# Edge messages of a graph network as sums of outer products over strips of 32 edges

### What is the reference?

```python
def _L3_gnn_ref(n_feat, e_feat, src, dst, lin0_w, ...):
    out = jax.nn.relu(n_feat @ lin0_w.T + lin0_b)
    h = out
    eh = jax.nn.relu(e_feat @ en1_w.T + en1_b)
    w_e = (eh @ en2_w.T + en2_b).reshape(-1, D, D)
    for _ in range(STEPS):                      # 6
        msg = jnp.einsum('ei,eio->eo', out[src], w_e)
        agg = jax.ops.segment_sum(msg, dst, num_segments=n_nodes) + conv_bias
        m = jax.nn.relu(agg)
        h = _gru_cell(m, h, gru_wih, gru_whh, gru_bih, gru_bhh)
        out = h
    return out
```

### What was edited?

Edges are grouped by destination into 1,625 groups of 8 neighbouring nodes (125 rows by 13 groups of a row's 100 nodes), each padded to whole strips of 32 edges. Four strips make a quad of 128 edges; there are 2,064 quads in 86 blocks of 24, and every strip holds edges of one group only. A new phase `order_groups` finds the places, in place of `order` by destination; `order` for the source stays.

In a step the message of an edge is no longer made. For a strip, the gathered row of 32 features is spread over the 8 node slots (one-hot, `quad_hit`), which gives 256 columns, and one matmul contracts over the strip's 32 edges: `eh` transposed times spread row. The result (128 x 256) is the sum over the edges of each node of outer(`eh`, state). ScalarE and VectorE move it to SBUF. After six quads the second layer `en2` is applied to those sums: 32 matmuls, one for each input feature, with 32 output columns each, that accumulate in PSUM over four column strips. The bias part is a further small matmul per quad. `GroupSums` folds the four column strips, joins the strips of one group by a matrix of 0 and 1 made once (phase `seg`), stores running sums to `sub_sums`, and GpSimd picks the last row of each group by indirect DMA. The two sums by destination in layer 2 use the same strips (`dst_sum`, in place of `gather_sum`). The edge network stores `eh` with edges on partitions (`quad_eh`), and its matmuls contract over 32 rows instead of a zero-padded 128.

```diff
+SLOTS = 8
+SUB = 32
+D0 = -(-NB // SLOTS)
+SET = 6
+SETS = 4
+QB = SET * SETS
+NBLK = -(-((E + LO * D0 * (SUB - 1)) // SUB) // (4 * QB))
+NQ = NBLK * QB
+NSUB = NQ * 4
+SB = QB * 4
...
-        order("src", dst_bucket, dst_lo, by_dst, DR, start_d)
+        order_groups()
...
+            def fold(self, pe, n):
+                pe.wait_ge(self.rowed, n)
+                by_slot = self.pairs[:, :].rearrange("k (n s) -> k s n", s=SLOTS)
+                for k in range(SLOTS):
+                    ins = pe.matmul(self.p_fold[0:SB, k * D:(k + 1) * D], by_slot[:, k, :], self.one, start=True, stop=True)
+                ins.then_inc(self.folded, 1)
+            def join(self, pe, n):
+                pe.wait_ge(self.rowed, n + 1)
+                pe.wait_ge(self.seg_in, n * 16)
+                pe.wait_ge(self.totalled, n)
+                pe.matmul(self.p_join[0:SB, :], self.seg[:, 0:SB], self.rows[:, :], start=True, stop=False)
+                pe.matmul(self.p_join[0:SB, :], self.seg[:, SB:2 * SB], self.total[:, :],
+                          start=False, stop=True).then_inc(self.joined, 1)
...
+                PAIRS = SET * SUB
+                WIDE = D * SLOTS
...
+                outer = [ph.sb(f"outer{h}", [P, D, PAIRS]) for h in range(2)]
+                p_outer = [ph.ps(f"p_outer{r}", [P, 2 * 512]) for r in range(3)]
...
+                def half(t, x):
+                    of = p_outer[(2 * t + x) % 3][:, :].rearrange("p (c n) -> p c n", c=2)[:, :, 0:WIDE]
+                    return of.rearrange("p c (i s) -> p c i s", s=SLOTS)
+                def outer_of(k, j):
+                    return outer[k % 2][:, :, :].rearrange("p i (q c s) -> p q c i s", c=4, s=SLOTS)[:, j]
...
-                        def times(i, s, j):
-                        def matrices(i, s, j):
-                        def sum_up(i, s, j):
...
+                        def times(b, k, j):
+                            t = k * SET + j
+                            pe.wait_ge(spreads, b * QB + (t + 2))
                             if j == 0:
+                                pe.wait_ge(eh_in[k], b * 16 + 16)
+                            pe.wait_ge(dve_moved, b * QB + (t - 1 + DVE_MOVED))
+                            for x in range(2):
+                                pe.wait_ge(act_moved, b * (2 * QB) + (2 * t + x - 2 + ACT_MOVED))
+                                for c in range(2):
+                                    rows = slice((2 * x + c) * SUB, (2 * x + c + 1) * SUB)
+                                    ins = pe.matmul(p_outer[(2 * t + x) % 3][:, c * 512:c * 512 + WIDE], eh[k][rows, j, :],
+                                                    spread[t % RING][rows, :, :], start=True, stop=True)
+                                ins.then_inc(outers, 1)
...
+                        def mix(k, n):
+                            for c in range(4):
+                                ins = pe.matmul(p_pair[c * D:(c + 1) * D, 0:PAIRS], en2_i[:, 4 * n + c, :],
+                                                outer[k % 2][:, 4 * n + c, :], start=n == 0, stop=n == D // 4 - 1,
+                                                skip_group_check=True)
+                            return ins
+                        def bias(k, j0, j1):
+                            for j in range(j0, j1):
+                                c = j % 4
+                                ins = pe.matmul(p_pair[c * D:(c + 1) * D, j * SUB:(j + 1) * SUB], xg[k][:, j, D:2 * D],
+                                                mt[k][:, j, 1:MW], start=False, stop=False, skip_group_check=True)
+                            return ins
...
+                        def move(b, k, j):
+                            t = k * SET + j
                             if j == 0:
+                                act.wait_ge(mixed, b * SETS + (k - 1 + MIXED))
+                            act.wait_ge(outers, b * (2 * QB) + (2 * t + 1 + OUTERS))
+                            act.copy(outer_of(k, j)[:, 0:2], half(t, 0)).then_inc(act_moved, 1)
+                            act.wait_ge(outers, b * (2 * QB) + (2 * t + 2 + OUTERS))
+                            act.copy(outer_of(k, j)[:, 2], half(t, 1)[:, 0]).then_inc(act_moved, 1)
...
-                        def add(g, s, j):
-                        def reduce(g, s, j):
...
+                        def spread_out(b, k, j):
+                            t = k * SET + j
+                            if j == 0:
+                                dve.wait_ge(rows_in[k], b * (16 * SET) + 16 * SET)
+                            if t == 0:
+                                dve.wait_ge(hits, b + 2)
+                            dve.wait_ge(outers, b * (2 * QB) + (2 * (t + 1 - RING) + OUTERS))
+                            at = t * SLOTS
+                            dve.tensor_tensor(spread[t % RING][:, :, :],
+                                              xg[k][:, j, 0:D][:, :, None].broadcast_to([P, D, SLOTS]),
+                                              p_hit[:, at:at + SLOTS][:, None, :].broadcast_to([P, D, SLOTS]),
+                                              ALU.mult).then_inc(spreads, 1)
+                        def move(b, k, j):
+                            t = k * SET + j
+                            if j == 0:
+                                dve.wait_ge(mixed, b * SETS + (k - 1 + MIXED))
+                            dve.wait_ge(outers, b * (2 * QB) + (2 * t + 2 + OUTERS))
+                            dve.tensor_copy(outer_of(k, j)[:, 3], half(t, 1)[:, 1]).then_inc(dve_moved, 1)
...
```

More of the change, by code:

```diff
@@ L169, in _ @@
                     dve.tensor_copy(iota_b16[:, :], ramp[:, :])
+                    dve.tensor_copy(strict[:, :], before[:, :])
+                    dve.tensor_tensor(upto[:, :], before[:, :], ident[:, :], ALU.add)
+                    for c in range(5):
+                        dve.tensor_scalar(from_strip[:, c:c + 1], iota_p[:, :], float(c * SUB), None, ALU.is_ge)
+                    dve.tensor_scalar(last_one[:, :], iota_p[:, :], float(SB - 1), None, ALU.is_equal)
+                    dve.drain()
+                    dve.tensor_tensor(strip[:, :], from_strip[:, 0:4], from_strip[:, 1:5], ALU.subtract)
+                    dve.drain()
+                    dve.tensor_scalar(strip_less[:, :], strip[:, :], -1.0, None, ALU.add)
                     dve.memset(before[:, NB:P], 0.0)
@@ L318, in _ @@
                     pe.wait_ge(tiled, 1)
[L319 to L326, removed]
+                    pe.matmul(p_first[:, 0:1], before[0:NB, :], tiles_f[:, :], start=True, stop=False)
+                    pe.matmul(p_first[:, 0:1], spare[:, :], ones[0:1, 0:1], start=False, stop=True).then_inc(firsts, 1)
+                    pe.wait_ge(begun_s, 1)
+                    for c in range(4):
+                        ins = pe.matmul(p_row[c][0:1, 0:RW], ones[0:NB, 0:1], begun[0:NB, c * RW:(c + 1) * RW],
+                                        start=True, stop=True)
+                    ins.then_inc(rows_s, 1)
                 @block.vector
@@ L332, in _ @@
                     dve.memset(spare[:, NB:P], float(TILES))
-                    for k in range(2):
-                        dve.tensor_scalar(tiles_i[:, k:k + 1], total[k][:, :], float(P - 1), None, ALU.add)
+                    dve.tensor_scalar(tiles_i[:, :], total[:, :], float(P - 1), None, ALU.add)
                     dve.drain()
@@ L345, in _ @@
                     dve.wait_ge(ramp_s, 1)
[L346 to L354, removed]
+                    dve.tensor_scalar(begun[:, :], tile_no[:, :], first_t[:, :], None, ALU.is_ge).then_inc(begun_s, 1)
@@ new lines, in _ @@
+                    dve.wait_ge(rows_s, 1)
+                    for c in range(4):
+                        dve.tensor_scalar(off_s[:, c * RW:(c + 1) * RW], p_row[c][0:1, 0:RW], -1.0, float(D),
+                                          ALU.add, ALU.mult)
+            ph.end()
+        with Phase('groups') as ph:
+            n_f = ph.sb("n_f", [LO, D0])
+            n_i = ph.sb("n_i", [LO, D0], I32)
+            subs = ph.sb("subs", [LO, D0])
+            run = ph.sb("run", [LO, D0])
+            ahead = ph.sb("ahead", [LO, 1])
+            none = ph.sb("none", [LO, D0])
+            gap = ph.sb("gap", [LO, D0])
+            p_ahead = ph.ps("p_ahead", [P, 512])
+            run_ok, ahead_ok = ph.sem("run_ok"), ph.sem("ahead_ok")
+            FULL = NB // SLOTS * SLOTS
+            with nc.Block() as block:
+                @block.tensor
+                def _(pe):
+                    pe.wait_ge(run_ok, 1)
+                    pe.matmul(p_ahead[0:LO, 0:1], strict[0:LO, 0:LO], run[:, D0 - 1:D0],
+                              start=True, stop=True).then_inc(ahead_ok, 1)
+                @block.vector
+                def _(dve):
+                    dve.tensor_reduce(n_f[:, 0:D0 - 1], deg[:, 0:FULL].rearrange("l (d s) -> l d s", s=SLOTS), AX, ALU.add)
+                    dve.tensor_reduce(n_f[:, D0 - 1:D0], deg[:, FULL:NB][:, None, :], AX, ALU.add)
```

(147 more changed lines are left out.)

927 lines of the change are left out of this document (622 added, 305 removed).

### What does the profiler show before the change?

The page is one execution under the profiler, slowest core; times in us unless marked ns, Lnnn a source line. Parts: engine busy times, 40 slices in busy tenths (PEclk is TensorE's granted clock), DMA queues, the critical chain, the costliest instruction groups (busy, mean ns, idle before and its releaser), DMA issues. The chain is left out here.

```text
span 43279.0 us, 515794 instructions
## 1 busy us (share of the span) xinstructions
PE 29924.3 (69%) x99425; PEld 18224.7 (42%) x99426; DVE 28466.2 (66%) x63440; ACT 11334.4 (26%) x26426; POOL 31028.6 (72%) x31499
## 2 busy tenths in 40 slices
PE   5222234444474222269999999999999999999998
PEld 5332333334363222234444444444444444444444
DVE  7333322222263222269998998999899989998998
ACT  0000001111110000024444444444444444444443
POOL 1666655555504656678887887888788878887887
PEclk8555556655555555579999999999999999999999
DMA  1110012211120010011111111111111111111111
GB/s 46 41 41 23 20 40 61 62 28 21 24 74 18 12 12 12 12 35 45 45 45 43 45 45 43 45 45 45 43 45 45 45 43 45 45 45 43 45 45 42
DMA packets 1367356, 1682.92 MB, mean 39 GB/s; under 512 B 847196, under 2 KB 1012047, under 8 KB 1252303
## 3 DMA queue, kind: packets, MB, share of 16 engines
q1 hardware_dynamic: 664232, 1115.69, 8.0%
q0 software_dynamic: 669696, 495.09, 7.7%
q10 hardware_dynamic: 31680, 57.69, 0.4%
HBM read 1393.98 MB, written 274.47 MB: 39 GB/s over the span
## 5 line engine op out<-in xcount | busy, mean ns | idle before, releaser
L1703 PE MATMUL l3m_p_w<-en,l3m_hid 128*128 128x512 f32 x42240 | 21549.4, 634 | 1653.4 <-DVE l3m_prod L1769 974.9
L1753 DVE TENSOR_REDUCE l3m_xg<-l3m_prod 128x32 f32<-128x1024 f32 x10560 | 12815.9, 1214 | 65.5 <-issue 56.5
L1625 POOL DMA_INDIRECT l3m_xg<-wide_table,l3m_mt x10560 | 10369.7, 982 | 2384.6 <-issue 1970.5
L1634 POOL TENSOR_TENSOR l3m_prod<-l3m_rest,l3m_xg 128x384 f32<-128x384 f32 x10560 | 10676.4, 1011 | 1014.7 <-ACT l3m_rest L1680 835.4
L1703 PEld LDWEIGHTS l3m_p_w<-en,l3m_hid 128*128 128x128 f32 x42240 | 7440.8, 196 | 7339.9 <-issue 6029.0
L1680 ACT COPY l3m_rest<-l3m_p_w 128x384 f32<-128x384 f32 x10560 | 5061.2, 479 | 13554.6 <-PE l3m_p_w L1703 12551.6
L1765 DVE TENSOR_TENSOR l3m_prod<-l3m_p_w,l3m_xg 128x512 f32<-128x512 f32 x10560 | 7208.2, 683 | 1867.9 <-issue 1492.9
L1715 PEld LDWEIGHTS l3m_p_sum<-l3m_xg,l3m_apart 128*125 128x125 f32 x21120 | 4057.5, 192 | 5266.9 <-issue 3714.9
L1668 ACT ACTIVATE l3m_apart<-iota_lo,l3m_mt 128x125 f32<-128x125 f32 x10560 | 4241.0, 402 | 0.7 <-DMA l3m_mt<-dst_meta 0.6
L1715 PE MATMUL l3m_p_sum<-l3m_xg,l3m_apart 128*125 128x64 f32 x21120 | 3534.4, 250 | 22.9 <-DVE l3m_xg L1753 22.9
L857 POOL DMA_INDIRECT l2a_xg<-table,l2a_mt x1760 | 1680.3, 955 | 2446.4 <-DMA l2a_mt<-dst_meta 1896.9
(11 more groups left out here) (328 smaller groups left out, 22567.8 us busy)
## 6 DMA issues: line engine op xcount, KB each, us to landing
l3m_hid<-hid_t SPq DMA_DIRECT2D x660, 1024.0 KB
l3m_xg<-wide_table,l3m_mt POOLq DMA_INDIRECT x10560
hid_t<-l_hid SPq DMA_DIRECT2D x110, 1024.0 KB, 4.1
order_src_bk<-dst_bucket SPq DMA_DIRECT2D x52, 808.0 KB
order_dst_bk<-src_bucket SPq DMA_DIRECT2D x52, 808.0 KB
by_dst<-order_src_empty SPq DMA_DIRECT2D x28, 1071.0 KB, 24.4
l_rec<-by_dst SPq DMA_DIRECT2D x110, 272.0 KB, 3.7
l_xg<-table,l_mt POOLq DMA_INDIRECT x1760
```

The lines of the kernel that those rows point to most:

```text
L1625: pool.indirect_dma_start(xg[s][:, j, 0:2 * D], None, wide_table[:, :], bass.IndirectOffsetOnAxis(ap=mt[s][:, j, 0:1].bitcast(I32), axis=0 ...
L1634: pool.tensor_tensor(o_i(prod[j % RING][:, OWN:HD]), o_i(rest[j % RING][:, :]), state_of(s, j, REST), ALU.mult).then_inc(pooled, 1)
L1703: ins = pe.matmul(p_w[j % 2][:, c * 512:(c + 1) * 512], hid[s][:, j * P:(j + 1) * P], en2[:, c * 512:(c + 1) * 512], start=True, stop=True)
L1753: dve.tensor_reduce(xg[s][:, j, 2 * D:3 * D], o_i(prod[j % RING][:, :]), AX, ALU.add).then_inc(msgs, 1)
```

### What were the times without the change?

| | us |
|---|---|
| median of 3 runs (43266.50 to 43307.88) | 43291.39 |
| the profiled execution's own time | 43280.86 |
| its span | 43279.0 |
| PE busy | 29924.3 (69%) |
| DVE busy | 28466.2 (66%) |
| POOL busy | 31028.6 (72%) |
| ACT busy | 11334.4 (26%) |

### Did it help?

New time over old: 1.3591, so slower.

The kernel after the change takes 58843.64 us, the median of 8 runs (58816.68 to 58851.99), against 43297.38 us for the kernel before it in 8 runs. The ratio is 1.3591, with a 95% interval of 1.3576 to 1.3605: slower by 15.5 ms.

The account below looks back on a forecast made before the run. TensorE was taken to bound the message steps at 1.45 us a quad. Sum: 43.3 - 24.3 + 1.0 + 18.0 + 0.4 = 38.4 ms (old steps out; gates, quads, grouping in); predicted 38400 us, 35600 to 44500.

Parts of the forecast that it names:

- the forecast gain of 4.9 ms: Whole kernel: the predicted fall from 43.3 ms before the change to 38.4 ms after it.
- That spreading, moving and gathering allow 1.3 us a quad: Six message steps: VectorE's spreading and moving, ScalarE's moving (about 1.0 us) and GpSimd's gathers (1.27 us) allow 1.3 us a quad.
- That TensorE decides, at 1.45 us a quad: Six message steps: TensorE sets the pace; overlap on separate strips brings 4.1 us a quad to 1.45, 18.0 ms for 12384 quads.
- The rival: TensorE in the steps: one of two f32 passes hides; a quad takes 2.04 us or more, kernel about 45.7 ms; slower 0.20.
- Metadata in time: GpSimd in the steps: only gathers, at 1.27 us a quad; no time was set down for waiting on metadata.
- Setup at 0.4 ms: Outside the steps: the grouping of edges, its tables and the final pick add some 0.4 ms.
- the sums of layer 2 unchanged at 2.6 ms: Layer 2: the two smaller gathers, paced by GpSimd at 1.27 us, stay near 2.6 ms each.

### Why was the prediction wrong?

The prediction was 38.4 ms, with a range of 35.6 to 44.5 ms and a chance of 0.78 for faster. The kernel took 58.8 ms, 15.5 ms more than before.

The main cause: GpSimd's gathers, issued back to back, hold TensorE's results up. The old steps had a 1.0 us multiplication on GpSimd between gathers; the change took it away and left nothing but gathers. During a run of 18 of them, half a quad of outer products that began at 34916.50 us by its record reached its reader 17.5 us later. A useless multiplication of 128 columns after each gather, and nothing else, took the kernel from 58.8 to 49.4 ms. The second cause is one fetch in SyncE's queue that waits for the join of a block's sums, with the next block's metadata behind it: issued two sets later it brings 5.0 ms, to 53.8 ms. Both edits together give 44.7 ms, so 14.1 ms lie in these two. They made most of the loss, but the forecast gain of 4.9 ms had gone without them: at 44.7 ms the kernel is still 3.3% slower than before. It went in two other terms, TensorE's time for a block and the setup.

Step by step:

- **That spreading, moving and gathering allow 1.3 us a quad.** The sizes were right: VectorE's two parts take 411 and 424 ns, ScalarE's two 588 and 377 ns, a gather 943 ns and a gap of 0.30 us. The conclusion failed, and with it the prediction's forecast of 38.4 ms: it took GpSimd's gathers as an engine's time that runs beside the others, and they aren't. What they do to TensorE was a term put at nothing, and it measured 9.4 ms by spacing them and 12.1 ms by leaving them out. The gap had been read off layer 2, where TensorE waits for rows anyway (1942.0 us of such waits in its first sum), so that a hold-up would hardly show. The evidence was in the trace of the kernel before, in layer 1, where ScalarE sat idle for 23.96 us during such a run, and got four transposes 28.5 us after they had begun.
- **That TensorE decides, at 1.45 us a quad.** At full clock, with nothing in the way, quads follow each other at 1.50 us (outer products beginning at 34911.89 and 34913.39 us), and this includes two groups of mixing and the bias. The step was nearly right for a quad and left out what a block adds. With the gathers left out and the fetch later, a block takes 40.2 us, 1.68 us a quad; with spaced gathers 44.1 us, 1.84 us a quad, so some of that is still the gathers. The timeline without gathers names some of the rest: the fold of a block took 3.08 us in 16 small records, and in the 10 us around it the granted clock was 0.68, after 1.00 in the 20 us ahead of it. At 12384 quads, 1.84 us instead of 1.45 us is 4.8 ms, nearly all of the 4.9 ms that the change was to gain. With no gathers in the steps at all and the fetch later the kernel takes 42.7 ms in its one run, 1.4% less than before.
- **The rival, in which an f32 matmul runs in two passes and only one hides behind its neighbour on another strip (45.7 ms).** It gave the right sign for a reason that isn't there. Matmuls on separate strips overlap better than that: eight records of 256 columns took 0.71 us, where half of the 510 ns that a record of 512 columns costs when nothing overlaps makes 2.04 us, a factor of 2.9. The mixing's 16 records of 192 columns took 0.86 us against 3.06 us, a factor of 3.6. The Trainium skill, TensorE: Matmul & The Clock Gate, in "Part 3: Packing small matmuls — row/col tiling", reports 3.07 times for four row tiles of 32 rows; the trace agrees in size.
- **Metadata in time.** The prediction let GpSimd gather at 1.27 us a quad without a wait, which takes metadata to be there; it has no term for it. Two of the four sets of buffers were free in time. What held their fetch back was the wait of another fetch ahead of it in the same queue (4.4 ms of waiting in 10 ms). The term measured 5.0 ms.
- **Setup at 0.4 ms, and the sums of layer 2 unchanged at 2.6 ms.** Setup grew by about 2.4 ms (the first step begins at 21.3 ms instead of 18.8). From first to last gather, a sum of layer 2 takes 3.31 ms (14405.3 to 17714.4 us) instead of 2.65, layer 0 with its edge network 3.61 instead of 2.95, the sort by destination 2.81 instead of 2.44. The two sums together give 1.3 ms of it. In each there are 304 more gathers, 0.38 ms at 1.24 us, and in the second GpSimd waits for metadata for 0.82 ms instead of 0.50.

The sum with the measured terms: 38.4 predicted, 4.8 for a quad's 1.84 us and 2 for setup give 45.2 ms, 0.5 more than the 44.7 measured with the gathers spaced and the fetch later; from there the 14.1 ms of the two causes lead to 58.8.

What stays open is how gathers hold TensorE. Whether the matmul itself waits or only its signal to the reader, whether the issue of the gathers or the landing of their rows does it, and at which spacing between 1.24 and 1.62 us it ends, no run here tells. The amount of DMA traffic is not the reason: the DMA engines were busy for 0.11 to 0.23 of held-up stretches, and for 0.30 of the time with gathers spaced and the fetch later. Gathers that didn't write to SBUF, or a plain DMA of the same rows, weren't tried.

### What carries over to other kernels?

Before work is taken off GpSimd that stands between indirect gathers, look in the trace for a run of back-to-back gathers and ask when the readers of TensorE's results are released in it; busy times of matmuls don't show it. Two edits tell whether it matters: a small multiplication behind each gather, and the gathers left out. Spread gathers over the time in which TensorE works. In a DMA queue that serves several buffers, place each fetch by when its own wait ends: one that waits for the end of a block belongs behind the fetches that the next block needs first.

### What did the runs show of the hardware that was not expected?

- With gathers of 0.94 us every 1.24 us, results of matmuls reached their readers 17.5 and 19.8 us (two halves of a quad in a step) and 28.5 us (four transposes, layer 1 of the kernel before) after the matmuls began. With gathers every 1.62 us it was 0.8 us. The Trainium skill, SBUF — State Buffer, in "SBUF: two separate sides", holds that DMA ports and engine ports can't contend and that TensorE never waits on a shared port. By that section the hold-up would arise elsewhere, which no run here shows or rules out; that TensorE's results come late during gathers is what these runs show, and there the measurement decides.
- GpSimd's gather and a multiplication of 128 columns together take 1.62 us, of which the multiplication is 0.47 us: the issue gap shrank from 0.30 to 0.16 us, so 0.47 us more work cost GpSimd 0.38 us a gather.
- f32 matmuls of 32 rows by 256 columns on separate row strips ran 2.9 times as fast as one after the other (0.71 us against 2.04), and those with 32 output columns on separate column strips 3.6 times (0.86 us against 3.06). The times one after the other are estimates from the 510 ns of a record of 512 columns in the kernel before.
- TensorE's granted clock went from 1.00 to 0.56 and 0.50 while it waited during a run of gathers; half a quad's outer products then took 1.22 us instead of 0.70.
